# Three node stages of a graph network, rewritten as one program each over groups of four node blocks

**Trace summary.** The page is one execution under the profiler, slowest core; times in us unless marked ns, Lnnn a source line. Parts: engine busy times, 40 slices in busy tenths (PEclk is TensorE's granted clock), DMA queues, the critical chain, the costliest instruction groups (busy, mean ns, idle before and its releaser), DMA issues. The chain is left out here.

```text
span 5291.9 us, 84068 instructions
## 1 busy us (share of the span) xinstructions
PE 3290.7 (62%) x16492; PEld 2123.3 (40%) x16492; DVE 3736.0 (71%) x8132; ACT 1974.1 (37%) x4393; POOL 3621.2 (68%) x3613
## 2 busy tenths in 40 slices
PE   3355555553555555543788888988864566666665
PEld 2354554543333333322345444544533333333333
DVE  8566666664555555545499999999973577777773
ACT  8211111111444444431255555555541344444442
POOL 6677777776777777740577777777751777777773
PEclk9999999999755555555699999999985789899896
DMA  1233333333676776730466666666640555555551
GB/s 45 50 76 75 76 76 75 76 74 72 220 230 224 227 227 223 228 98 3 136 186 189 188 188 188 188 189 186 186 131 18 149 178 175 176 177 175 176 177 54
DMA packets 707460, 765.03 MB, mean 145 GB/s; under 512 B 259480, under 2 KB 539160, under 8 KB 707416
## 3 DMA queue, kind: packets, MB, share of 16 engines
q1 hardware_dynamic: 417496, 396.15, 25.9%
q0 software_dynamic: 121952, 207.85, 14.4%
q10 hardware_dynamic: 167968, 160.55, 8.8%
HBM read 474.65 MB, written 289.52 MB: 144 GB/s over the span
## 5 line engine op out<-in xcount | busy, mean ns | idle before, releaser
L1177 POOL DMA_INDIRECT e_kv<-kv_tab,e_idx x808 | 901.8, 1116 | 370.1 <-issue 195.6
L550 POOL DMA_INDIRECT rec_s<-r_rec,r_place_i x808 | 824.3, 1020 | 247.5 <-issue 221.0
L1372 POOL DMA_INDIRECT e_bg<-b_tab,e_idx x808 | 804.9, 996 | 255.6 <-issue 231.6
L942 POOL DMA_INDIRECT e_x<-in_x,e_idx x707 | 735.1, 1040 | 237.1 <-issue 205.4
L512 PE MATMUL r_got<-r_seen,r_hot_t 128*128 128x25 f32 x1616 | 379.6, 388 | 451.8 <-issue 323.5
L512 PEld LDWEIGHTS r_got<-r_seen,r_hot_t 128*128 128x128 f32 x1616 | 359.9, 328 | 467.9 <-issue 326.4
L454 DVE SCALAR_TENSOR_TENSOR r_junk<-r_row,key,consts 128x128 bf16<-128x128 int32 x808 | 238.0, 350 | 347.4 <-DMA r_row<-in_src_flat 347.4
L1455 DVE SCALAR_TENSOR_TENSOR e_bg<-e_wd,weight_s,e_bg 128x128 f32<-128x128 f32 x808 | 231.1, 348 | 245.5 <-DMA e_bg<-b_tab,e_idx 245.4
L531 ACT CAST r_hot_t<-r_flip 128x512 f32<-128x512 bf16 x202 | 118.2, 585 | 736.6 <-PE r_flip L497 736.6
L1098 DVE TENSOR_SCALAR e_cap<-e_y 128x512 f32<-128x512 f32 x101 | 47.0, 465 | 461.1 <-ACT e_y L1066 456.8
L1412 PE MATMUL e_z<-e_h,e_w 128*128 128x512 f32 x404 | 267.1, 748 | 159.1 <-ACT e_h L1432 159.1
(11 more groups left out here) (328 smaller groups left out, 8927.3 us busy)
## 6 DMA issues: line engine op xcount, KB each, us to landing
run<-e_rows ACTq DMA_DIRECT2D x404, 256.0 KB
run<-e_rows ACTq DMA_DIRECT2D x202, 260.0 KB
r_row<-in_src_flat SPq DMA_DIRECT2D x202, 256.0 KB
q_rows<-e_zero SPq DMA_DIRECT2D x101, 512.0 KB
a_rows<-e_zero SPq DMA_DIRECT2D x101, 512.0 KB
e_qg<-q_rows SPq DMA_DIRECT2D x202, 256.0 KB
e_ag<-a_rows SPq DMA_DIRECT2D x202, 256.0 KB, 3.9
e_keep<-keep_d SPq DMA_DIRECT2D x303, 128.0 KB
```

The source lines that it names most:

```text
L550: pool.indirect_dma_start(rec_s, bass.IndirectOffsetOnAxis(place_i[:, ch.s, t:t + 1], 0), rec[:, ch.s, t, :], None).then_inc(sent[ch.s], 16)
L942: pool.indirect_dma_start(sent_x[:, un.s, q, h, :], None, a["x"], bass.IndirectOffsetOnAxis(idx[:, un.s, h, q:q + 1], 0)).then_inc(got[un. ...
L1177: pool.indirect_dma_start(kv_g[:, ch.s, t, :], None, kv_tab, bass.IndirectOffsetOnAxis(idx[:, ch.s, t:t + 1], 0)).then_inc(got[ch.s], 16)
L1372: pool.indirect_dma_start(b_g[:, ch.s, t, :], None, b_tab, bass.IndirectOffsetOnAxis(idx[:, ch.s, t:t + 1], 0)).then_inc(got[ch.s], 16)
```

**Old kernel.**

| what | us |
|---|---|
| time, median of 3 runs | 5314.73 (5296.79 to 5318.75) |
| the profiled execution, its own time | 5293.85 |
| its span in the profile | 5291.9 |
| busy VectorE | 3736.0 |
| busy GpSimd | 3621.2 |
| busy TensorE matmuls | 3290.7 |
| busy ScalarE | 1974.1 |

**Reference program.**

```python
# layer 0: aggr = segment_sum(mish(x[src] + edges @ We + be), dst)
n = (1.0 + epsilon) * x + aggr
x = layernorm(x + mish(concat([n, glob]) @ W1 + b1) @ W2 + b2)
# layer 1: sum, max and mean of edge_attr over src
h = concat([seg_sum, seg_max, seg_mean, u])
x = layernorm(x + relu(h @ W1 + b1) @ W2 + b2)
# layer 2: attention; tables first, then the edges, then
h = layernorm(x, ln1_g, ln1_b); q, k, v = h @ Wq + bq, h @ Wk + bk, h @ Wv + bv
out = agg @ Wp + bp + x
o = layernorm(out, ln2_g, ln2_b)
x = layernorm(x + gelu(o @ W1 + b1) @ W2 + b2 + out)
# layer 3: agg = segment_sum(silu(silu([x[src], x[dst], dist] @ eW1 ..) @ eW2 ..), src)
x = layernorm(x + silu(concat([x, agg]) @ nW1 + nb1) @ nW2 + nb2)
```

**Change tried.** Three helpers for products, MLPs and norms go, and each node stage becomes one block with its own program on each engine. The table stages of layers 2 and 3 become the tail of the node stage before them. The 25 blocks are taken in seven groups of four (the last has one). `staged` writes out, for each engine, its parts in a fixed order for each step, each part with its own lag in groups. The weights are loaded by 38 small transfers in the first part of the sort, into buffers of their own. The gain and shift of the two inner norms and the biases go into weights or into the residual once at the start of a stage. ScalarE's square root with VectorE's reciprocal is replaced: in layers 0 and 1 by ScalarE's Ln and Exp, elsewhere by a chain of small integer and float steps on VectorE. Products out of the tables are copied out of PSUM by ScalarE. The core of the diff:

```diff
-GB = 5
-GROUPS = BLOCKS // GB
+NB = 4
+NG = -(-BLOCKS // NB)
+NC = NB * P
 BIG = 1.0e38
...
+def staged(parts, steps=NG):
+
+    lag = max(d for _, d in parts)
+    for k in range(steps + lag):
+        for part, d in parts:
+            if 0 <= k - d < steps:
+                part(k - d)
...
+        w0a, w0g, w0glob, w0b1, w0b2, w0eps = (sb("w0" + n, s) for n, s in (
+            ("a", [D, 2 * P]), ("g", [D, 2 * P]), ("glob", [D, 1]), ("b1", [P, 2]), ("b2", [P, D]), ("eps", [P, 1])))
...
+        weight_views = [
+            (w0a[:, :], a["L0_W1"][0:D, :]), (w0g[:, :], a["L0_W1"][D:2 * D, :]),
...
+                    @block.sync
+                    def _(sp):
+                        for t, view in weight_views:
+                            sp.dma_start(t, view).then_inc(weights_in, 16)
...
-        def take_ends(pool, table, k, agg, landed):
+        def rows_of(g):
+
+            return slice(g * NB, min((g + 1) * NB, BLOCKS))
+
+        def blocks_in(g):
+
+            return min(NB, BLOCKS - g * NB)
...
+        def chained(dve, name):
+
+            done, links = sem(name), [0]
+
+            def link(ins):
+                links[0] += 1
+                ins.then_inc(done, 1)
+                dve.wait_ge(done, links[0])
+            return link
+
+        def center(dve, link, src, rows, cent, sq, stat):
+
+            n = rows.stop - rows.start
+            c, q = cent[:, 0:n, :], sq[:, 0:n, :]
+            link(dve.tensor_reduce(stat[:, 0, 0:n], src[:, rows, :], AX, ALU.add))
+            link(dve.tensor_scalar(stat[:, 1, 0:n], stat[:, 0, 0:n], 1.0 / D, None, ALU.mult))
+            link(dve.tensor_tensor(c, src[:, rows, :], bcast_last(stat[:, 1, 0:n], D), ALU.subtract))
+            link(dve.tensor_tensor(q, c, c, ALU.mult))
+            return c, dve.tensor_reduce(stat[:, 2, 0:n], q, AX, ALU.add)
+
+        def norm_rows(dve, link, src, rows, cent, sq, stat):
+
+            n = rows.stop - rows.start
+            c, last = center(dve, link, src, rows, cent, sq, stat)
+            link(last)
+            var, root, t = stat[:, 3, 0:n], stat[:, 4, 0:n], stat[:, 0, 0:n]
+            link(dve.tensor_scalar(var, stat[:, 2, 0:n], 1.0 / D, LN_EPS, ALU.mult, ALU.add))
+            link(dve.tensor_scalar(t.bitcast(I32), var.bitcast(I32), 1, None, ALU.logical_shift_right))
+            link(dve.tensor_scalar(root.bitcast(I32), t.bitcast(I32), -1.0, RSQRT_SEED, ALU.mult, ALU.add))
+            for _ in range(RSQRT_STEPS):
+                link(dve.tensor_tensor(t, root, root, ALU.mult))
+                link(dve.scalar_tensor_tensor(t, t, -0.5, var, ALU.mult, ALU.mult))
+                link(dve.scalar_tensor_tensor(root, t, 1.5, root, ALU.add, ALU.mult))
+            return c, bcast_last(root, D)
+
...
+        def nodes01():
...
+                        for g in range(NG):
+                            for b in range(rows_of(g).start, rows_of(g).stop):
+                                for table, k, rows, landed in ((run0, 1, agg0[:, b, :], landed0), (run1, 0, cat[:, b, 0:2 * DE], landed1)):
+                                    pool.indirect_dma_start(rows, None, table,
+                                                            bass.IndirectOffsetOnAxis(end_i[k][:, b:b + 1], 0)
+                                                            ).then_inc(landed[g], 16)
...
+                        link(dve.tensor_scalar(wg[0:D, :], w2qkv[:, :], w2g1[:, :], None, ALU.mult))
...
+                        def keep1(g):
+                            rows, n = rows_of(g), blocks_in(g)
+                            dve.wait_ge(prod1_made, g + 1)
+                            dve.tensor_tensor(o1[:, rows, :], prod1[:, 0:n, :], bcast_mid(w1b2[:, :], n), ALU.add).then_inc(o1_made, 1)
...
+                        def scaled(g, j, dst):
+                            rows, n = rows_of(g), blocks_in(g)
+                            dve.wait_ge(root_made[j], g + 1)
+                            return dve.tensor_tensor(dst[:, rows, :], cent[:, j, 0:n, :], bcast_last(stat[:, j, 4, 0:n], D), ALU.mult)
+
+                        def centered(g, j):
+                            wait(dve, varlog_made[j], g)
+                            _, last = center(dve, link, x, rows_of(g), cent[:, j], sq, stat[:, j])
+                            last.then_inc(var_made[j], 1)
+
+                        def norm_a(g):
+                            rows, n = rows_of(g), blocks_in(g)
+                            part = x[:, rows, :]
+                            dve.wait_ge(prod0_made, g + 1)
+                            dve.tensor_tensor(part, prod0[:, 0:n, :], xb[:, rows, :], ALU.add).then_inc(x1_made, 1)
+                            dve.wait_ge(x1_made, g + 1)
+                            centered(g, 0)
+
+                        def norm_b(g):
+                            part = x[:, rows_of(g), :]
+                            link(scaled(g, 0, x))
+                            dve.wait_ge(o1_made, g + 1)
+                            link(dve.tensor_tensor(part, part, o1[:, rows_of(g), :], ALU.add))
+                            centered(g, 1)
+
+                        def norm_c(g):
+                            link(scaled(g, 1, x))
+                            centered(g, 2)
+
+                        def norm_d(g):
+                            scaled(g, 2, h).then_inc(h_made, 1)
+                        staged([(finish0, 0), (norm_a, 2), (finish1, 0), (norm_b, 2), (cap, 0), (keep1, 0), (mish, 1), (norm_c, 2), (square, 0),
+                                (norm_d, 2)])
+                        dve.wait_ge(h_made, NG)
...
+                        def take_out(g):
+                            for b in range(rows_of(g).start, rows_of(g).stop):
+                                act.wait_ge(tail_made, b + 1)
+                                act.copy(qkv[:, b, :], tail_p[:, 0:3 * P]).then_inc(out_made, 1)
...
+                        staged([(flatten0, 0), (root(0), 2), (biased, 0), (flatten1, 0), (root(1), 2), (relu1, 0), (expo, 0),
+                                (root(2), 2), (invert, 0), (flatten_h, 2), (take_out, 2)])
...
+                        def turn_h(g):
+                            pe.wait_ge(h_made, g + 1)
+                            wait(pe, flat1_made, min(g + 3, NG))
+                            wait(pe, flath_made, g)
+                            for i in range(blocks_in(g)):
+                                mm = pe.transpose(flip1[0:D, i * P:(i + 1) * P], h[:, g * NB + i, :], eye)
+                            mm.then_inc(turnedh, 1)
+
+                        def multiply_h(g):
+                            pe.wait_ge(flath_made, g + 1)
+                            for i in range(blocks_in(g)):
+                                wait(pe, out_made, g * NB + i)
+                                pe.matmul(tail_p[:, 0:3 * P], flath[:, g % 2, i * P:(i + 1) * P], wg[:, :],
+                                          start=True, stop=True).then_inc(tail_made, 1)
+                        staged([(turn0, 0), (hide0, 0), (turn1, 0), (hide1, 0), (multiply1, 0), (turn_h, 2), (multiply_h, 2),
+                                (multiply0, 1)])
...
+        def nodes2():
...
+                        def attend(g):
+                            rows, n = rows_of(g), blocks_in(g)
+                            dve.wait_ge(prod_made, g + 1)
+                            dve.tensor_tensor(res[:, rows, :], prod[:, 0:n, :], xb[:, rows, :], ALU.add).then_inc(res_made, 1)
+                            dve.wait_ge(res_made, g + 1)
+                            c, scale = norm_rows(dve, link, res, rows, cent, sq, stat)
+                            dve.tensor_tensor(o[:, rows, :], c, scale, ALU.mult).then_inc(o_made, 1)
+                            dve.wait_ge(o_made, g + 1)
+                            link(dve.tensor_tensor(res[:, rows, :], res[:, rows, :], x[:, rows, :], ALU.add))
+
+                        def close(g):
+                            rows, n = rows_of(g), blocks_in(g)
+                            dve.wait_ge(prod2_made, g + 1)
+                            dve.tensor_tensor(res[:, rows, :], prod2[:, 0:n, :], res[:, rows, :], ALU.add).then_inc(x2_made, 1)
+                            dve.wait_ge(x2_made, g + 1)
+                            c, scale = norm_rows(dve, link, res, rows, cent, sq, stat)
+                            dve.tensor_tensor(x[:, rows, :], c, scale, ALU.mult).then_inc(x_made, 1)
+                        staged([(finish, 0), (attend, 1), (close, 2)])
...
+                        staged([(flatten, 0), (flatten_o, 1), (gelu, 1), (flatten_x, 2), (take_out, 2)])
...
+                        staged([(turn, 0), (project, 0), (turn_o, 1), (hide, 1), (multiply, 1), (turn_x, 2), (multiply_x, 2)])
...
+        def nodes3():
...
+                        staged([(finish, 0), (close, 1)])
...
+                        staged([(turn, 0), (hide, 0), (multiply, 0)])
...
         nodes01()
         end_stage()
-        tables2()
-        end_stage()
         edges2()
```

(200 more changed lines are left out.)

566 lines of the change are left out of this document (312 added, 254 removed).

**Outcome.**

| what | before | after |
|---|---|---|
| time, median of 4 runs, us | 5307.3 (5296.8 to 5318.8) | 5227.9 (5218.7 to 5235.0) |
| the profiled execution, its own time | 5293.85 | 5225.21 |
| its span | 5291.9 | 5223.4 |
| busy VectorE / TensorE matmuls / GpSimd | 3736.0 / 3290.7 / 3621.2 | 3800.9 / 3318.1 / 3646.9 |

What follows compares the result with a forecast made beforehand. No engine bounds the node work; small programs wait for one another. Savings of 25, 62 and 20 us in three stretches make about 107, giving 5208 us, between 5150 and 5260, faster by over 0.5% with 0.92.

Steps and rivals of the forecast that it cites:

- the mechanism: Node work: four loads of weights with barriers go, and gathers, products and norms of different groups overlap; about 107 us saved.
- second stretch: Second stretch of node work, layer 2's nodes with layer 3's tables: about 130 us instead of 193, 62 saved.
- three stretches: The node work between edge stages and sort, the only part said to move: 280, 193 and 98 us, 571 in all.
- four loading programs: Node work: the change takes away four loads of weights with their barriers; no separate size was given.
- window of 193 us: The time the prediction took for the second stretch in the kernel before.
- third stretch: Last stretch of node work: nearly 10 us a step, about 78 us instead of 98, 20 saved.
- first stretch: First stretch of node work: steps of about 34 us, about 255 us instead of 280, 25 saved.
- fixed order: First stretch: VectorE's next norm waits for layer 0's second product, behind transposes and four table products; step about 34 us.
- some 30 operations at 0.4 us: First stretch: VectorE's work in a step of four groups' parts, about 20 us with a wait for the relu product.
- start, filling and draining: First stretch, beside five steps: 12 us for the first gathers, 35 to fill and 40 to drain.
- The rest: Edge stages and sort: they stay, and the early loads beside the sort should cost nothing.

Runs made afterwards that it cites:

- second set of runs: The changed kernel with nothing altered, run once more beside ten runs of the kernel before (median 5318.4 us): 5231.1 us, ratio 0.9849.

**Why the prediction was right, and where one term was too large.**

The prediction was 5208 us, 107 less than 5314.7; measured were 5227.9, 79 less, and 87 less in a second set of runs (5231.1 against 5318.4). The direction held, and so did the mechanism in the second stretch and, as far as its trace shows, in the third; in the first the new program gave nothing beyond the early loads. Over the three stretches 90.3 us were saved of the 107: 12.5 are missing in the first, 2.0 in the second and 2.2 in the third.

**Main cause.** The node work before was a chain of small programs, each waiting for the one before, with every engine idle more than half of the time. In one program per stage the engines work on different groups at once. Most of the gain from that lies in the second stretch, the nodes of layer 2 with the tables of layer 3: it fell from 188.1 to 128.1 us. With the lags between groups set to zero and nothing else changed, that stretch took 200.8 us and the kernel 5301.7, so the overlap between groups carries what the loads don't. The second cause is the early loads. Put alone into the kernel before, they gave 27 us over the three stretches (13.9, 8.2 and 4.8) and took the kernel from 5318.4 to 5279.0, which is 39 of the 87 us that the whole change gave beside it. The prediction counted four loading programs; five went.

**The second stretch** was forecast at about 130 us, with steps of 16 us on TensorE's serial path and 13 on VectorE. It took 128.1, with steps of 15.2, here from the first transposes of one group to those of the next:

```profile
3988.76 1.11 PE L1123 MATMUL n_flip<-consts,n_agg 128*128 128x128 f32 x4
...
4003.97 1.11 PE L1123 MATMUL n_flip<-consts,n_agg 128*128 128x128 f32 x4
```

Between these two TensorE waits only for ScalarE's copies, 2.8 us in all, and VectorE's part of a step takes 13.0 us where it waits for nothing. So TensorE with ScalarE's copies sets the step, as forecast. The saving was put at 62 and was 60.0: the window of 193 us held 4.9 that belong to no node stage, and the new stretch was 1.9 shorter than forecast. The two errors partly cancel.

**The third stretch** was forecast at 78 us and took 78.3. The saving was put at 20 and was 17.8, as the stage itself had taken 96.1 and not the 98 of a rounded window. No run took the overlap out of this stretch. In its traces VectorE's wait for the gathered rows fell from 41.5 to 10.4 us, and 4.8 of the 17.8 us come with the early loads alone.

**The first stretch** is the term that missed. The fixed order was read rightly: after the last norm part TensorE transposes h, makes four table products from one bank, and only then layer 0's second product. The step was put at 34 us and is 34.6, VectorE's wait in it 12.14 us. Its parts are VectorE from the add to the last norm operation, 20.3 us; the transposes of h with their copy, 2.2, which the prediction named without a price; the table products, 8.1, and layer 0's second product, 3.5, forecast at 8 and 3.6; and 0.5 between. The 20 us for VectorE came out by luck: "some 30 operations at 0.4 us" make 12, and the step has 47 operations, busy 18.1 us, and 3.2 us of wait for the relu product. With layer 0's second product moved ahead of the tables the step fell to 29.4 us and the stretch from 262.8 to 232.7, and the kernel took 5196.6 us against 5231.1 beside it. What failed is the saving, "about 255 instead of 280: 25 saved"; it was 12.5. Of the 12.5 missing, 4.7 lie on the left side: the window of 280 us had that much in it that belongs to no node stage (275.3 when cut at its events). The other 7.8 are the sum: start, filling and draining were put at 12, 35 and 40 us, which with five steps of 34 makes 257, and 255 was written. Measured were 14.8 us to the first group's rows, 36.6 to the first residual add, 168.0 for the five steps and 43.4 behind them, together 262.8. The early loads alone give as much there: 261.4 us in the old form. So in that stretch the new program's overlap gained nothing, and at least the 30 us that the moved product gave back were lost to the order.

**The rest** was taken as unmoved. The early loads cost little in the sort, as forecast: the first stretch begins 0.3 to 5.9 us later in the five profiles that have them (0.9 in the changed kernel's first). But the edges of layer 3 move by themselves. They took 1067.3 us in the profile before and 1075 to 1092 in five profiles of kernels with the early loads, at VectorE's busy time unchanged and always 261 to 263 us more than their gathers together. So the difference of two spans (68.5 us) is not the gain of the change (90.3 us in the three stretches); the medians, 79 and 87 us, lie between. Whether some of it is a cost of the change stays open.

**Work that was added** didn't stop the gain. VectorE's busy time in the three stretches rose from 178.7 to 243.2 us, by more and shorter operations and, in the second and third, by the twelve small steps that replace the root. In the second stretch it doesn't count, as VectorE's 13.0 us fit beside TensorE's 15.2; in the first VectorE's 20.3 us are part of the step. An operation on 256 columns takes 0.42 us and one on 128 takes 0.29, hence about 0.16 us that don't depend on the width (0.29 less the 0.13 that 128 columns cost), paid seven times where a norm over all blocks paid it once. The Trainium skill, page "VectorE: DVE Perf Modes", section "The TRN2 errata — SBUF-src ops pay a fixed extra latency per instruction", says that small tiles pay a fixed latency per instruction, and states about 150 cycles for it, an estimate of 0.16 us at its 0.96 GHz; the trace agrees.

The root on ScalarE needed a second function table in the first stretch before (two table loads of 1.28 us); by Ln and Exp there is one. By the Trainium skill, "ScalarE: Activation LUTs", section "Table sets: the hidden batching unit", both lie in one set; the trace agrees, with one table load of 1283 ns in the stretch.

**What to carry to other kernels.**

In a stage made of small dependent programs on mostly idle engines, putting all groups through one program with lags can be worth more than loading the weights early (here 52 us beyond the loads' 8 in the second stretch) or nothing beyond it (the first stretch), depending on the order within the program; look at the waits, not at busy time, to tell. When the order of parts on an engine is fixed, put the product that another engine waits for ahead of products that feed only stores, and check what that exposes next. Cut a stage at its own first and last events before taking a difference, and repeat the profile of the untouched stages before blaming the change for what they do.

**What the runs showed of the hardware.**

The granted clock of TensorE was 0.50, the lower of its two levels (1.2 GHz), through the first and second stretch in all six profiles, with TensorE busy 40 to 62% of the time. The third stretch has the same program in four profiled executions, two of the changed kernel and two of the changed kernel with an earlier stage reordered. In one of the four the clock rose to the upper level (2.4 GHz) half way, after the same instructions at the same spacing as in the others. TensorE's timeline of the changed kernel in the second set of runs, two hidden products of neighbouring groups:

```profile
5176.59 2.07 PE L1260 MATMUL n_hidp<-n_flata,w3a 128*128 128x512 f32 x2
...
5184.86 1.13 PE L1260 MATMUL n_hidp<-n_flata,w3a 128*128 128x512 f32 x2
```

From there steps took 5.7 us instead of 9.2, and the stretch 68.5 us instead of 78.3. The other three stayed at the lower level to the end and took 78.2 to 78.3 us; what made the one rise is not shown. The indirect gathers in the edges of layer 3 averaged 996 to 1028 ns in the six profiles with no change in their code; over 808 of them that makes 26 us, about the 24.5 that the stage varied by.
